# Tile-by-tile attention on one core: blocks turned a tile later, products begun a tile later, a quarter of each group's blocks sent from ScalarE's queue

### What does this kernel compute?

```python
# x (1354, 256), adj (1354, 1354), Wq, Wk, Wv (256, 2048), Wout (2048, 256); 8 heads
q, k, v = ((x @ W).reshape(8, 1354, 256) for W in (Wq, Wk, Wv))
a = einsum('hnd,hmd->hnm', q, k) / 16 + adj + adj
a = where(adj == 0, -1e6, a)
a = where(adj == 0, 0, softmax(a))
out = einsum('hnm,hmd->hnd', a, v).transpose(1, 0, 2).reshape(1354, 2048) @ Wout
y = layernorm(x + out)
```

### Which lines change?

`turn_blocks(i - 1)` now stands between the `bias` and the `denominator` of tile i. A group's `high`, `low`, `attend`, `product_high`, `product_low` and `project` begin one tile later, and a group's first part is 5 steps of 11, not 6. Of the 16 DMAs of a `shuffle` SyncE keeps 12, and ScalarE issues the last four (`shuffle_last`), on every second tile. The end of the lists is rearranged to fit.

```diff
--- before.py
+++ after.py
@@ -34,7 +34,7 @@
 EDGES = 3
 TERMS = ((0, 0), (0, 1), (1, 0))
 SPANS = ((0, 512), (512, 1024), (1024, N))
-HALVES = ((0, 6), (6, TILES))
+HALVES = ((0, 5), (5, TILES))
 MASKED = 1e30
 FLOOR = 1e6
 NOFLOOR = 3e38
@@ -54,6 +54,18 @@
 
     j = min(t // 2, GROUPS - 1)
     return j, t - 2 * j
+
+
+def attended(i):
+
+    h, t = i // TILES, i % TILES
+    if t < 3:
+        return GROUPS * h - 2, (0, 4, 8)[t], (4, 8, TILES)[t]
+    return GROUPS * h + (t - 1) // 2 - 2, (HALVES[1][0], 0)[t % 2], (TILES, HALVES[0][1])[t % 2]
+
+
+def begun(i):
+    return attended(i)[0]
 
 
 def program(nc, x, adj, wq, wk, wv, wout, y):
@@ -339,7 +351,7 @@
                 sp.wait_ge(pt_clear, 2)
                 if g >= 2:
                     sp.wait_ge(av_done, 2 * (g - 2) + 2)
-                for a in range(4):
+                for a in range(3):
                     w = min(WIDE[j], COLS[j] - a * WIDE[j])
                     for q in range(4):
                         nb = len(range(q, BLOCKS, 4))
@@ -554,25 +566,42 @@
                         act.wait_ge(set_full[s], SET_ENDS[s])
                 nc.scalar.activation(v2[0][:, k0:k1, :], vraw[:, k0:k1, :], ACT.Copy).then_inc(v_hi, 1)
 
+            def shuffle_last(g):
+
+                h, j = g // GROUPS, g % GROUPS
+                src = turned[g % 2][:, 0:BLOCKS * WIDE[j]].rearrange("p (b w) -> p b w", w=WIDE[j])
+                dst = pt_lo_t[g % 2][:, :, :].bitcast(FP32)
+                act.wait_ge(blocked, h * TILES + 2 * j + TOGETHER[j])
+                act.wait_ge(pt_clear, 2)
+                if g >= 2:
+                    act.wait_ge(av_done, 2 * (g - 2) + 2)
+                w = min(WIDE[j], COLS[j] - 3 * WIDE[j])
+                for q in range(4):
+                    nb = len(range(q, BLOCKS, 4))
+                    act.dma_start(dst[SQ * q:SQ * q + SQ, 0:nb, 3 * WIDE[j]:3 * WIDE[j] + w],
+                                  src[3 * SQ:P, q:BLOCKS:4, 0:w]).then_inc(moved[g % 2], 16)
+
             for i in range(H * TILES):
                 h, t = i // TILES, i % TILES
-
-                g = GROUPS * h + t // 2 - 2
-                if t in (3, 4):
-                    values_high(h, t - 3)
+                if t in (4, 5):
+                    values_high(h, t - 4)
+                if (t == 0 or t % 2 == 1 and t >= 3) and begun(i) >= 0:
+                    high(begun(i), 1)
                 if t == TILES - 1 and h < H - 1:
                     for c in range(3):
                         split_k(h + 1, c)
-                if t % 2 == 0 and t >= 2 and g >= 0:
-                    high(g, 1)
                 exp(i)
+                if t % 2 == 0 and t >= 2 and begun(i + 1) >= 0:
+                    high(begun(i + 1), 0)
                 normalise(i)
-                if t % 2 == 1 and g >= 0:
-                    product_high(g)
-                if t % 2 == 1 and g + 1 >= 0:
-                    high(g + 1, 0)
+                if t % 2 == 0 and t >= 2 and begun(i) >= 0:
+                    product_high(begun(i))
+                if t % 2 == 0 and t < TILES - 1 and GROUPS * h + t // 2 > 0:
+                    shuffle_last(GROUPS * h + t // 2 - 1)
 
             g = GROUPS * H - 1
+            shuffle_last(g)
+            high(g - 1, 1)
             product_high(g - 1)
             high(g, 0)
             high(g, 1)
@@ -690,21 +719,22 @@
                 split_k(0, c)
             for i in range(H * TILES):
                 h, t = i // TILES, i % TILES
-                g = GROUPS * h + t // 2 - 2
                 bias(i)
                 if t == TILES - 1 and h < H - 1:
                     for c in range(3):
                         split_k(h + 1, c)
-                if t % 2 == 0 and t >= 2 and g >= 0:
-                    low(g, 1)
+                if i > 0:
+                    turn_blocks(i - 1)
                 denominator(i)
-                if t % 2 == 0 and t >= 2 and g > 0:
-                    add(g - 1)
-                turn_blocks(i)
-                if t % 2 == 1 and g >= 0:
-                    product_low(g)
-                if t % 2 == 1 and g + 1 >= 0:
-                    low(g + 1, 0)
+                if (t == 0 or t % 2 == 1 and t >= 3) and begun(i) >= 0:
+                    low(begun(i), 1)
+                    if begun(i) > 0:
+                        add(begun(i) - 1)
+                if t % 2 == 0 and t >= 2:
+                    if begun(i + 1) >= 0:
+                        low(begun(i + 1), 0)
+                    if begun(i) >= 0:
+                        product_low(begun(i))
 
             def statistics(n):
                 p = PAIRS[n]
@@ -733,10 +763,14 @@
                                             rstd[0:rows, t:t + 1], ALU.subtract, ALU.mult).then_inc(z_normed, 1)
 
             g = GROUPS * H - 1
+            turn_blocks(H * TILES - 1)
+            low(g - 1, 1)
+            add(g - 2)
+            for n in range(3):
+                statistics(n)
             product_low(g - 1)
             add(g - 1)
-            for n in range(4):
-                statistics(n)
+            statistics(3)
             low(g, 0)
             low(g, 1)
             finish(0, 0, TILES - 3)
@@ -855,28 +889,23 @@
                 last.then_inc(rows_turned, 1)
 
             for i in range(H * TILES):
-                h, t = i // TILES, i % TILES
-                g = GROUPS * h + t // 2 - 3
+                g, k0, k1 = attended(i)
                 scores(i)
-                if t >= 2 and t % 2 == 0:
-                    if g >= 0:
-                        project(g)
-                    if g + 1 >= 0:
-                        attend(g + 1, 0, 6 if t < TILES - 1 else 4)
-                elif t >= 2 and g + 1 >= 0:
-                    attend(g + 1, 6, TILES)
-                elif t < 2 and h > 0:
-                    attend(GROUPS * h - 2, (4, 8)[t], (8, TILES)[t])
+                if k0 == 0 and g > 0:
+                    project(g - 1)
+                if g >= 0:
+                    attend(g, k0, k1)
             g = GROUPS * H - 1
-            attend(g - 1, 4, TILES)
+            project(g - 2)
+            attend(g - 1, 0, TILES)
+            for n in range(3):
+                rows_back(n)
             project(g - 1)
-            for n in range(4):
-                rows_back(n)
+            rows_back(3)
             attend(g, 0, TILES)
             project(g)
             for n in (4, 5):
                 rows_back(n)
-
 
 # ---- launch: one core; inputs and output as the reference has them ----
 def kernel(x, adj, L0_gnn_Wq, L0_gnn_Wk, L0_gnn_Wv, L0_gnn_Wout):
```

### Where does the old version spend its time?

How to read it: one execution, slowest core, us unless ns; L and a number is a source line. 1 busy time by engine, 2 the same in 40 slices (tenths; PEclk the granted TensorE clock), 3 DMA queues, 4 the chain that set the end, 5 groups by cost and what they waited for, 6 DMA issues and landing times.

```text
span 1074.2 us, 14500 instructions
## 1 busy us (share of the span) xinstructions
PE 960.3 (89%) x5588; PEld 862.2 (80%) x5588; DVE 624.9 (58%) x822; ACT 515.7 (48%) x557; POOL 261.5 (24%) x234
## 2 busy tenths in 40 slices
PE   7999994978989998999899979989998999989955
PEld 6999973657878887888788869878987888888845
DVE  5212332036765757576676676676577576757563
ACT  4333321436455645655464645555555564565530
POOL 0000001015222413241334135221522251324100
PEclk9999998988999999999899999999999899999987
DMA  8469978558869686869576867777785868676731
GB/s 303 190 239 314 315 261 306 240 153 214 213 182 214 171 199 182 223 148 234 148 220 144 259 162 192 203 204 163 215 186 179 203 179 192 186 183 144 171 69 52
DMA packets 272504, 213.58 MB, mean 199 GB/s; under 512 B 233842, under 2 KB 250784, under 8 KB 269034
## 3 DMA queue, kind: packets, MB, share of 16 engines
q1 hardware_dynamic: 272436, 212.66, 71.8%
HBM read 110.70 MB, written 42.29 MB: 142 GB/s over the span
## 4 chain that ended last, share of the span: by engine, by line
PE 41%; DVE 23%; ACT 12%; SPq 9%; DMA 8%; issue 6%; POOL 0%; DVEq 0%; ACTq 0%
PE ps L826 18%; PE ps L805 15%; DVE pt_lo L669 6%; SPq L346 6%; ACT prob L528 5%; DVE turned L661 5%; PE ps L779 5%; ACT prob L520 5%; DMA edge<-in_adj 5%; DVE prob L640 4%; PE ps L790 2%; SPq L278 2%; PE ps L839 2%; DVE k_lo L628 2%; DVE absent L614 1%
## 5 line engine op out<-in xcount | busy, mean ns | idle before, releaser
L826 PE MATMUL ps<-pt_hi,v_hi 128*128 128x256 f32 (+3 forms) x880 | 258.6, 294 | 20.1 <-DVE pt_lo L669 19.4
L520 ACT ACTIVATE prob<-prob,nmin 128x1354 f32<-128x1354 f32 x88 | 125.7, 1429 | 276.9 <-DVE nmin L640 276.9
L826 PE MATMUL ps<-pt_lo,v_hi 128*128 128x256 f32 (+3 forms) x880 | 255.6, 291 | 0.0
L826 PE MATMUL ps<-pt_hi,v_lo 128*128 128x256 f32 (+3 forms) x880 | 255.1, 290 | 0.0
L805 PE MATMUL ps<-k_hi,q_hi 128*128 128x512 f32 x528 | 204.1, 387 | 32.3 <-DVE nmin L640 19.0
L661 DVE STREAM_TRANSPOSE turned<-prob 128x1376 f32<-128x1376 f32 x88 | 141.8, 1612 | 107.2 <-ACT prob L528 107.2
L805 PE MATMUL ps<-k_lo,q_hi 128*128 128x512 f32 x528 | 201.9, 382 | 0.0
L805 PE MATMUL ps<-k_hi,q_lo 128*128 128x512 f32 x528 | 200.3, 379 | 0.0
L429 POOL TENSOR_TENSOR q_hi<-qraw,zeros 128x256 fp32r<-128x256 f32 x88 | 83.8, 952 | 433.8 <-PE ps L805 258.4
L826 PEld LDWEIGHTS ps<-pt_hi,v_hi 128*128 128x128 f32 (+1 forms) x880 | 168.3, 191 | 26.2 <-issue 26.2
L826 PEld LDWEIGHTS ps<-pt_lo,v_hi 128*128 128x128 f32 (+1 forms) x880 | 168.3, 191 | 0.0
(11 more groups left out here) (81 smaller groups left out, 1135.6 us busy)
## 6 DMA issues: line engine op xcount, KB each, us to landing
edge<-e_spill SPq DMA_DIRECT2D x85, 677.0 KB, 5.6
pt_lo<-turned SPq DMA_DIRECT2D x384, 88.0 KB, 2.3
kraw<-k_spill SPq DMA_DIRECT2D x8, 1354.0 KB, 6.2
qraw<-q_spill SPq DMA_DIRECT2D x8, 1354.0 KB, 8.3
v_spill<-v_out SPq DMA_DIRECT2D x10, 1024.0 KB, 4.9
vraw<-v_spill SPq DMA_DIRECT2D x8, 1280.0 KB
pt_lo<-turned SPq DMA_DIRECT2D x128, 80.0 KB, 2.3
pt_lo<-turned SPq DMA_DIRECT2D x72, 132.0 KB, 2.9
```

What stands on the lines that cost most here:

```text
L520: nc.scalar.activation(prob[b][:, 0:N], prob[b][:, 0:N], ACT.Exp, bias=nmin[:, b:b + 1], scale=-1.0, accum_out=dsum[:, b:b + 1]).then_inc( ...
L826: last = nc.tensor.matmul(o_ps[:, d, 0:c], v2[a][0:rows, k, d * P:(d + 1) * P], p, start=k == 0 and n == 0, stop=k == TILES - 1 and n == 2)
```

### How long did it take before?

| what | value |
|---|---|
| median of three runs | 1081.49 us |
| profiled execution, its own time | 1076.03 us |
| its span | 1074.2 us |
| TensorE busy | 960.3 us (89%) |
| VectorE busy | 624.9 us (58%) |
| ScalarE busy | 515.7 us (48%) |
| mean granted TensorE clock | 0.957 |

### Faster or slower?

Run time went up by 0.71%.

| | before | after |
|---|---|---|
| median | 1080.76 us (20 runs) | 1087.10 us (20 runs) |
| ratio | | 1.0071, 95% interval 1.0054 to 1.0088 |
| span of the profiled execution | 1074.2 us | 1084.0 us |
| mean granted TensorE clock | 0.957 | 0.945 |
| one head, mean of six | 102.1 us | 102.5 us |

The change made the kernel 0.7% slower; the forecast was 1041 us. One head is the time between the first splits of q of two heads on GpSimd, (922.42 - 309.70) / 6 before and (925.04 - 309.86) / 6 after, from the timelines.

A forecast was written before the change was run, and what follows sets the result against it. It took a ring through VectorE's list to hold up TensorE in a head's body, with bias waits at head boundaries. Gains 20 + 21 + 3 less 4 make 40 us: 1041 us, range 1016 to 1064 us.

The forecast's parts named there:

- The ring through VectorE: Head's body: TensorE waits on VectorE's list; later turning and division wait off it remove most o_lo waits, about 20 us.
- The head's boundary and the queries' load: Between heads: half of some 6 us lost goes, 3 us at 7 boundaries, 21 us; 4 us deducted for issues and q load.
- The end: Kernel's end, where all 16 DMA issues stand in the chain: four fewer save 3 us.
- The rival of ScalarE's issues: 2.9 us of issues ahead of each group's exponential lengthen the ring 1.2 us for 40 groups: 1130 us; slower, chance 0.08.
- The clock: At head boundaries, scores behind the bias wait take 6.67 us instead of 3.71, as at half the clock.

### Why was the prediction wrong?

The forecast was 1041 us and 40 us of gain; the kernel took 1087.1 us, 6.3 more than before. The main cause is the load of the next head's queries: it comes too late for the faster body, and issued ahead of the block DMAs it alone takes the changed kernel from 1087.1 to 1042.4 us, 44.7 less, of a miss of 46.1. The value split in GpSimd's list (22.1 us) and the order of the end (10.9 us) were not foreseen either. With all three put right the changed kernel takes 1008.8 us, so the gain that the forecast described is real.

- **The ring through VectorE: right in its mechanism.** The step was that turning a tile later and beginning products later takes TensorE's wait for o_lo away. Within a head that came true: a pair of tiles fell from 18.07 to 16.74 us, and the 22 waits for o_lo of about 0.5 us there, 11.6 us in all, are gone. The forecast read its 20 us from all 24.9 us of o_lo waits, but 13.3 of them stood at the 7 boundaries, and 11.8 us are left there; 13.1 us went, not 20. With the turning put back to its old place in the kernel with all three mends it takes 1117.4 us, not 1008.8, with 80.8 us of o_lo waits.
- **The head's boundary and the queries' load: the step that failed.** The forecast counted 3 us at each of 7 boundaries as gained, 21 us, since only the bias and o_lo seemed to hold TensorE up there. It booked the load of q, together with ScalarE's issues, at a cost of 4 us. Instead TensorE's waits for q and the bias at the boundaries rose from 21.1 to 35.4 us, and all of the 35.4 are for q. The load of the next head's q stands on SyncE's queue behind the block DMAs of the fourth group. In the changed kernel those are issued from 599.26 to 609.82 us, the load at 611.05 us, its split begins at 619.38 us, and the scores wait 3.5 to 5.8 us at a boundary, 5.2 in most. The load was free to go at about 597 us. Issued ahead of the block DMAs it takes these waits away, and a head falls from 102.5 to 96.6 us. The mistake was to look at how much later the load would be, and not at how much earlier a faster TensorE would want its data: the waits of 0.25 to 2.5 us for q_lo before were the warning. In the kernel before, the load moved ahead of the last four block DMAs gave only 4.5 us: the waits for the bias stayed, 11.2 us, and those for the blocks grew by 16.5 us.
- **The value split in GpSimd's list: not seen at all.** ScalarE makes the high part of the values (`v_hi`) one tile later, at tiles 4 and 5, and the second of them behind its four DMA issues, for which it stands idle 2.1 us. GpSimd's list kept the low part (`v_lo`) at tiles 2 and 3, ahead of the split of q for tile 6. The scores of tile 6 wait 2.0 to 2.7 us, and 6 times of 7 they then run slow. Moving `v_lo` and the Wout split behind it took the kernel with the q load first from 1042.4 to 1020.3 us, 22.1 less. Moving `v_lo` alone in the changed kernel gave 2 to 6 us: the Wout split waited 6.58 us in front of it and the wait only changed its name.
- **The end: wrong sign.** 3 us were forecast as a gain from four issues fewer. Instead the last `attend` begins 35.7 us after the last scores, not 26.5 us. ScalarE issues its four DMAs (3.58 us) before it splits the last but one group, and VectorE does row statistics ahead of `o_lo` and of the last group's split. With both orders turned round the interval is 25.1 us and the time 10.9 us less; how much each of them gives wasn't run.
- **The rival of ScalarE's issues: refuted as it was put, but not free.** It had them lengthen the ring by 1.2 us a group, to 1130 us. The ring no longer sets the pace within a head, and with SyncE sending all blocks the changed kernel takes 1084.8 us, only 2 to 6 us less; with all three mends SyncE alone is 15.9 us slower. Yet the mid-head wait needs them: with SyncE sending all it is gone, while the boundary waits rise to 6.6 to 10.2 us. So that wait comes of the issues and of GpSimd's order together: it went with SyncE sending all, and it went with `v_lo` moved and the Wout split behind it.
- **The clock.** Most of the long waits cost twice. Behind the 5.2 us wait the scores take 5.46 us at a granted clock of 0.70, behind the 2.2 us wait 5.54 us at 0.69, where undisturbed ones take 3.71 us at 1.00. Behind the latter, matmuls of 512 columns first follow each other at 0.43 us and then at 0.24 us, which are the levels of 1.2 and 2.4 GHz. Not every wait has this behind it: with the q load first, only 2 of the 7 mid-head waits of 2.1 to 3.2 us were followed by slow scores. The granted clock between 315 and 885 us is 0.97 before, 0.96 after, 0.99 with the q load first, and 1.00 with both q waits gone. The forecast counted this as part of the boundary loss but expected it to shrink.

Why the body came out level (102.1 and 102.5 us a head) is thus a sum: 9.1 us a head of waits and slow matmuls at the boundary and in mid-head (102.5 to 93.5, shown by taking them away) against the gain within the head. That the sum is so near zero is chance. What stays open: how much the products' later start gives the kernel before by itself, what the first part of 5 steps in place of 6 does, and what the kernel before would gain from the value and Wout splits in another place; none of these was run.

### What carries over to other kernels?

When a change shortens the ring that ends last, go through every list of every engine for the work just behind it. Compare when its result is ready with when the faster kernel will want it; a wait of a few tenths of a us is such a place. A shift by one tile has to be carried through all lists: here the turning alone took the kernel before to 1196 us, the whole change with GpSimd's list, the q load and the end left behind gave 1087, and with them brought along 1009. In this kernel the load that the next stage needs belonged ahead of the burst of small DMA issues on the same queue (44.7 us), though not in the midst of them in the kernel before (4.5 us). The drain at the end has to be ordered anew, since work moved into it meets work that was harmless there (10.9 us).

### What did the runs show of the hardware?

- Most block DMAs cost the issuing queue 0.6 to 0.8 us: 16 took 10.6 to 12.3 us on SyncE in most groups of the kernel before, and on ScalarE one took 0.76 us in the mean in the kernel after. Just behind the 1354 KB load of q the same issues are slower: 16 took 16.1 to 17.9 us, elsewhere in that kernel mostly 10.6 to 12.2, and of one such 17.18 us a single issue took 4.83. Part of this isn't the load of q: where it stood behind the blocks, 16 issues of the fourth group, which follow the loads of the values, took 12.6 to 15.4 us in the changed kernel with SyncE sending all. With four of the 16 on ScalarE the kernel with the three mends is 15.9 us faster. The Trainium skill, "Trainium Kernel Development and Optimization", Key Constraints, says that DMAs issued from several engines run on the same 16 DMA engines and that this only saves the sequencer's issue time. The runs fit that: SyncE's burst behind the load shrank from 16.1 to 17.9 us to 12.9 to 14.5. Which engines moved the bytes no run here shows; that the issue time isn't a constant they do show.
- GpSimd's split of q takes 0.74 us alone and 2.13 us at 570.46 us, while VectorE does its own two-input split from 569.82 to 572.00 us. In the kernel after 7 of the 88 splits of q into q_lo took 2.1 us, and each of the 7 ran for 1.5 us beside such a split of VectorE; two that met one for 0.5 and 0.7 us took no longer than usual. In the kernel with the three mends none ran beside one, and none took over 0.75 us. The Trainium skill, "GPSIMD Engine Reference", Specifications, names contention with VectorE instructions that have two SBUF inputs; the trace agrees, and 1.4 us of the chain to the mid-head wait are from it, as far as GpSimd's recorded spans can be trusted.
